# Moving three small jobs between engines in a graph-attention kernel: low part of u, key-block splits, last step of the norm

**Profile.** The page is one execution under the profiler, slowest core; times in us unless marked ns, Lnnn a source line. Parts: engine busy times, 40 slices in busy tenths (PEclk is TensorE's granted clock), DMA queues, the critical chain, the costliest instruction groups (busy, mean ns, idle before and its releaser), DMA issues.

```text
span 261.6 us, 5058 instructions
## 1 busy us (share of the span) xinstructions
PE 252.4 (96%) x1596; PEld 211.9 (81%) x1596; DVE 226.5 (87%) x605; ACT 213.0 (81%) x388; POOL 199.7 (76%) x249
## 2 busy tenths in 40 slices
PE   7998999999999999999999999999999999999990
PEld 7887787878878887888878887887878788787890
DVE  1989878998989899899989889899989989998473
ACT  4599989797998969887997979898898979787620
POOL 5563957559688996979999796879779796949851
PEclk9999999999999999999999999999999999999996
DMA  6989989997799999999899999999998889940112
GB/s 164 329 159 118 277 145 187 109 277 85 131 168 237 160 195 138 147 204 164 174 168 209 158 187 144 168 214 164 194 159 174 107 150 200 99 76 1 44 40 81
DMA packets 30155, 41.23 MB, mean 158 GB/s; under 512 B 1968, under 2 KB 18352, under 8 KB 30128
## 3 DMA queue, kind: packets, MB, share of 16 engines
q0 software_dynamic: 8160, 15.73, 56.1%
q1 hardware_dynamic: 21824, 25.17, 27.8%
q10 hardware_dynamic: 144, 0.00, 0.0%
HBM read 37.75 MB, written 4.19 MB: 160 GB/s over the span
## 4 chain that ended last, share of the span: by engine, by line
PE 92%; DVE 4%; ACT 1%; issue 1%; POOL 1%; DVEq 0%; POOLq 0%
PE turned L587 20%; PE S L558 18%; PE mix L614 10%; PE S L566 9%; PE mix L622 8%; PE mix L620 8%; PE mix L621 8%; PE aux L664 3%; PE mix L506 2%; PE aux L519 2%; PE S L650 1%; DVE masked L899 1%; DVE leaky L873 1%; PE S L614 1%; DVE probsT_lo L958 1%
## 5 line engine op out<-in xcount | busy, mean ns | idle before, releaser
L587 PE MATMUL turned<-ident,probs 128*128 128x128 f32 x512 | 76.6, 273 | 1.0 <-DVE probsT_lo L958 0.6
L587 PEld LDWEIGHTS turned<-ident,probs 128*128 128x128 f32 x512 | 61.5, 140 | 17.8 <-issue 8.5
L781 ACT ACTIVATE probs<-masked,negmax 128x1024 f32<-128x1024 f32 x64 | 73.3, 1146 | 0.1
L773 ACT ACTIVATE leaky<-S 128x896 f32<-128x896 f32 (+7 forms) x63 | 40.8, 647 | 21.0 <-PE S L566 14.7
L958 DVE TENSOR_TENSOR probsT_lo<-turned,probsT_hi 128x512 fp32r<-128x512 f32 x62 | 42.6, 687 | 12.0 <-ACT probsT_hi L792 12.0
L899 DVE CUSTOM_DVE_ANT_0 masked<-leaky,edges,oldmin 128x896 f32<-128x896 f32 (+6 forms) x56 | 50.5, 901 | 1.3
L873 DVE SCALAR_TENSOR_TENSOR leaky<-S,leaky 128x896 f32<-128x896 f32 (+7 forms) x63 | 45.9, 729 | 6.1 <-ACT leaky L773 6.0
L792 ACT CAST probsT_hi<-turned 128x512 fp32r<-128x512 f32 x62 | 37.3, 602 | 10.0 <-PE turned L587 9.6
L396 POOL TENSOR_TENSOR late_lo<-probsT,late_hi 128x512 fp32r<-128x512 f32 x30 | 39.0, 1301 | 2.5
L394 POOL TENSOR_SCALAR late_hi<-probsT 128x512 fp32r<-128x512 f32 x30 | 28.8, 959 | 14.1 <-ACT probsT L792 14.1
L887 DVE CUSTOM_DVE_ANT_0 masked<-S,edges 128x128 f32<-128x128 f32 (+6 forms) x56 | 38.1, 681 | 0.0
(11 more groups left out here) (101 smaller groups left out, 479.7 us busy)
## 6 DMA issues: line engine op xcount, KB each, us to landing
edges<-in_adj_dram POOLq DMA_DIRECT2D x30, 512.0 KB, 7.5
edges<-no_edges SPq DMA_DIRECT2D x28, 512.0 KB, 4.4
out_dram<-normed SPq DMA_DIRECT2D x15, 256.0 KB, 3.7
x_sb<-in_x_dram SPq DMA_DIRECT2D x7, 512.0 KB, 6.2
adj_sb<-in_adj_dram SPq DMA_DIRECT2D x2, 512.0 KB, 7.4
adj_sb<-in_adj_dram SPq DMA_DIRECT2D x1, 1024.0 KB, 9.6
x_sb<-in_x_dram SPq DMA_DIRECT2D x2, 256.0 KB, 3.5
out_dram<-normed SPq DMA_DIRECT2D x2, 128.0 KB, 1.8
```

The costliest lines, as they stand in the source:

```text
L587: mm = nc.tensor.transpose(turned[:, half, k * P:(k + 1) * P], probs[:, t % 2, j * P:(j + 1) * P], ident[:])
L773: nc.scalar.mul(leaky_cols(J, J * P, N), S[:, t % 2, J * P:N], 1.0 / BIG).then_inc(copied, 1)
L781: nc.scalar.activation(probs[:, t % 2], masked[:, t % 2], ACT.Exp, bias=negmax[:, c:c + 1], scale=-1.0, accum_out=rowsum[:, c:c + 1]).then ...
```

**Timings so far.**

| what | value |
|---|---|
| time, median of 3 runs (lowest to highest) | 263.86 us (263.22 to 263.91) |
| the profiled execution: its own time | 263.4 us |
| the profiled execution: its span | 261.6 us |
| TensorE (PE) busy | 252.4 us, 96% |
| VectorE (DVE) busy | 226.5 us, 87% |
| ScalarE (ACT) busy | 213.0 us, 81% |
| GpSimd (POOL) busy | 199.7 us, 76% |
| from 60 to 220 us: PE, DVE, ACT, POOL busy | 160.00, 148.57, 139.07, 136.14 us |
| chain of waits that ended last | TensorE 92%, VectorE 4% |
| L384 POOL `u_lo<-u_sb,u_hi` | 14 times, median 1544 ns |
| L453 POOL `normed<-y,negmean,rstd` | 56 times, median 452 ns |
| L762 ACT `u_sb<-aux,a_sb` | 14 times, median 685 ns |
| L394 and L396 POOL, high and low part of one key block | 30 times each, mean 959 and 1301 ns |

**Task.**

```python
# x: (8, 1024, 128) float32, adj: (8, 1024, 1024) int32 (here 0 or 1)
h = x
e_0 = leaky_relu(einsum('bid,bjd->bij', h * a_0[:, 0], h), negative_slope=0.2)
...                                    # e_1, e_2, e_3 likewise, with a_1, a_2, a_3
scores = where(adj == 1, e_0, -9e15)   # adj == 2, 3, 4 would take e_1, e_2, e_3
alpha = softmax(scores, axis=-1)
x = layernorm(x + einsum('bij,bjd->bid', alpha, h), axis=-1)   # eps 1e-5
```

**Modification.**

- The low part of `u` no longer goes through `u_sb` (ScalarE) and a subtraction on GpSimd. VectorE computes `aux * a - u_hi` in one instruction, after `mask_new` of the step, and `back(g)` waits for this instruction.
- `LATE` goes from 2 to 1: key blocks 1, 2 and 3 of each group, and not only 2 and 3, are split by GpSimd and multiplied as three float32r products; key block 0 alone stays a float32 product. The split of x on GpSimd covers 7 blocks (896 columns), not 6 (768). The order of key blocks changes from 0 1 | 4 5 | 6 7 | 2 3 to 0 4 | 5 6 | 7 1 | 2 3.
- GpSimd computes `shifts = negmean * rstd` for a group, and ScalarE computes `normed` as four activations with that bias and the scale `rstd`, at the end of step 4g+17. Until now GpSimd computed `normed`.

```diff
-    LATE = G // 2
-    MIX_ORDER = (0, 1, 4, 5, 6, 7, 2, 3)
+    LATE = 1
+    MIX_ORDER = (0, 4, 5, 6, 7, 1, 2, 3)
...
-            def norm(g):                                  # GpSimd
+            def prepare_norm(g):
                 b = g % 2
                 find_rstd(g, slice(0, G))
                 pool.wait_ge(norm_step, 3 * g + 3)
-
-                pool.wait_ge(stored[b], 16 * (g // 2) + 16)
-                for k in range(G):
-                    ins = nc.gpsimd.tensor_scalar(normed[:, b, k], y[:, b, k], negmean[:, b, k:k + 1],
-                                                  rstd[:, b, k:k + 1], ALU.add, ALU.mult)
-                ins.then_inc(normed_ready, 1)
+                nc.gpsimd.tensor_tensor(shifts[:, b], negmean[:, b], rstd[:, b], ALU.mult).then_inc(shifts_ready, 1)
...
                 for n, half in x_turned_in(BACK + G * g - 2):     # TensorE, back(g)
-                    pe.wait_ge(u_ready, 2 * n + half - 1)
+                    pe.wait_ge(u_lo_ready, 2 * n + half + 1)
...
+            def norm(g):                                  # ScalarE
+                b = g % 2
+                act.wait_ge(shifts_ready, g + 1)
+                act.wait_ge(stored[b], 16 * (g // 2) + 16)
+                for k in range(G):
+                    ins = nc.scalar.activation(normed[:, b, k], y[:, b, k], ACT.Identity, bias=shifts[:, b, k:k + 1],
+                                               scale=rstd[:, b, k:k + 1])
+                ins.then_inc(normed_ready, 1)
...
                     high_u(n, half)                       # ScalarE, in step(s)
-                    whole_u(n, half)
...
                 if 0 <= s - TURN < T:
                     copy_turned(s - TURN, 1)
+                g, at = divmod(s - NORM - 1, G)
+                if at == 0 and 0 <= g < LAST_G - 1:
+                    norm(g)
...
+            def low_u(n, half):                           # VectorE
+                cols = slice(half * HALF, (half + 1) * HALF)
+                dve.wait_ge(u_hi_ready, 2 * n + half + 1)
+                nc.vector.scalar_tensor_tensor(out=u_lo[:, n % 2, cols], in0=aux[:], scalar=a_sb[:, 0:1],
+                                               in1=u_hi[:, n % 2, cols].bitcast(F32),
+                                               op0=ALU.mult, op1=ALU.subtract).then_inc(u_lo_ready, 1)
...
                     low_h(n, half)                        # VectorE, in step(s), after mask_new(s)
+                for n, half in x_turned_in(s - 1):
+                    low_u(n, half)
                 if 0 <= s - TURN < T - 2:
                     split_low_probs(s - TURN)
```

More of the change, by code:

```diff
@@ L103, in gat_residual_norm @@
         u_lo = sb("u_lo", [P, 2, N], F32R)
-        u_sb = sb("u_sb", [P, HALF])
         x_sb = sb("x_sb", [P, XS, TB, D])
@@ L120, in gat_residual_norm @@
         shift = sb("shift", [P, G])
+        shifts = sb("shifts", [P, 2, G])
         lifted = sb("lifted", [P, CHECKED])
@@ L151, in gat_residual_norm @@
         h_lo_ready = sem("h_lo_ready")
-        u_ready = sem("u_ready")
         u_lo_ready = sem("u_lo_ready")
@@ L183, in gat_residual_norm @@
         norm_step = sem("norm_step")
+        shifts_ready = sem("shifts_ready")
         normed_ready = sem("normed_ready")
@@ L375, in _ @@
             add_edges(STAGED // 2 + 1)
[L377 to L385, removed]
             def split_late(g, k):
@@ L449, in norm @@
                 pool.wait_ge(norm_step, 3 * g + 3)
-                pool.wait_ge(stored[b], 16 * (g // 2) + 16)
-                for k in range(G):
-                    ins = nc.gpsimd.tensor_scalar(normed[:, b, k], y[:, b, k], negmean[:, b, k:k + 1],
-                                                  rstd[:, b, k:k + 1], ALU.add, ALU.mult)
-                ins.then_inc(normed_ready, 1)
+                nc.gpsimd.tensor_tensor(shifts[:, b], negmean[:, b], rstd[:, b], ALU.mult).then_inc(shifts_ready, 1)
             def step(s):
-                for n, half in x_turned_in(s - 2):
-                    if s != G + 3:
-                        split_low_u(n, half)
                 if s < T and s % TB == 5:
@@ L465, in step @@
                     split_late(g, at)
-                if s == G + 2:
-                    split_low_u(1, 1)
                 g, at = divmod(s - NORM, G)
                 if at == 0 and 0 <= g < LAST_G - 1:
-                    norm(g)
+                    prepare_norm(g)
                 if s in (CHECKED + 1, T + 2):
@@ L757, in high_u @@
                               a_sb[:, 0:1]).then_inc(u_hi_ready, 1)
-            def whole_u(n, half):
-                act.wait_ge(u_lo_ready, 2 * n + half)
-                nc.scalar.mul(u_sb[:], aux[:], a_sb[:, 0:1]).then_inc(u_ready, 1)
             def copy_scores(t):
```

**Outcome.** The edit cost 11.7% of the run time.

The changed kernel takes 295.17 us (median of 4 runs, 293.4 to 297.93) where the kernel before takes 263.77 us beside it: a ratio of 1.1169, 95% interval 1.1144 to 1.1194. The ratio leaves out the run of 297.93 us, whose mean granted clock was 0.958, against 0.969 to 0.976 in the other three. The profiled span is 293.6 us, after 261.6 us: 32.0 us more.

A forecast was written before the change was run, and what follows sets the result against it. TensorE, busy without a gap from 60 to 220 us, was taken to bound the kernel. Waits of 10 x 1.5 + 4 x 0.4 = 16.6 us, less up to 1.5 us, gave 279 us, range 270 to 286 us.

The forecast's parts named there:

- TensorE bounds the kernel, and only less work or a new wait can move the end: From 60 to 220 us TensorE is busy without a gap and fills 92% of the chain of waits.
- The turning back waits for the low part of u: At back(g), VectorE's low part of u ends after back began before, costing 0.3 to 0.4 us per half, 14 halves.
- The norm pushes the copy of the scores, and with it all that follows: On ScalarE after its cast, 1.68 us of activations delay back; both waits together 1.5 us in 10 groups, 0.4 in 4.
- The rival: VectorE and ScalarE, busy 93% and 87%, absorb the work; TensorE keeps its saving; about 262 us; chance of faster 0.08.
- The time follows from the sum of waits: Over all groups, 10 x 1.5 + 4 x 0.4 = 16.6 us of waits, less up to 1.5 us, gives about 279 us.
- Up to 1.5 us come back where TensorE isn't held: One float32 key block (0.86 us) becomes three float32r products (0.69 us) in 15 groups; mostly hidden by the wait.
- GpSimd's relief is worth nothing by itself: Taking work off GpSimd gains nothing by itself, since TensorE does not wait for GpSimd.

**Why the prediction was wrong, and where it was right.**

The main cause of the slowdown is a chain that two parts of the change make together. ScalarE does the norm's four activations (1.67 us) between its cast of the turned probabilities and its copy of the scores. VectorE computes the low part of u behind the masks that hang on this copy, and TensorE may turn back only after it. These two parts together, with the key blocks as before, took 291.53 us, 27.8 us more than the kernel before; the low part of u on VectorE alone costs 10.2 us. With the same activations one step later in ScalarE's order the kernel took 280.85 us, 14.3 us less than 295.17, and TensorE's waits for the low part of u fell from 17.6 to 5.7 us. With the norm back on GpSimd it took 278.42 us, and with the low part of u back on its old path 278.94 us. The norm on ScalarE by itself, with the old path of u and the key blocks as before, was not run; with three split blocks and the old path of u it adds 3.2 us.

- **TensorE bounds the kernel, and only less work or a new wait can move the end: right for the kernel before.** Between 60 and 220 us its 160 busy us became 144.11, and the loss is in new waits and in a slower clock.
- **The turning back waits for the low part of u, 0.3 to 0.4 us in each of 14 halves of u: right in mechanism, low in size.** With this part alone put into the kernel before, there were 12 waits, since the first two halves are made before there is a turning back. Each took 0.36 to 0.71 us, 7.5 us in all, and the kernel took 273.95 us, 10.2 us more. The waits behind a mask of 256 columns grew from 0.36 to 0.62 us or more after the first group, where this mask is longer too (1.45 to 1.48 us, after 1.17); those behind a mask of 768 columns grew from 0.52 to 0.66 us or more, which its length (1.04 to 1.45 us) does not explain. The restart after each wait, about 0.2 us by the distances between turnings back, was left out.
- **The norm pushes the copy of the scores, and with it all that follows: right in mechanism, and the sum of the waits is near by luck.** The forecast was 10 x 1.5 + 4 x 0.4 = 16.6 us of waits; measured were 17.6 us. But the single waits were not alike: five of 2.6 us and five of 0.66 us, in turn, where ten of 1.5 us were forecast. In the deep one that was followed the copy came 1.43 us later, and the mask of 768 columns took 1.90 us instead of 1.02. In the shallow ones the mask of 256 columns took 0.48 us where it had taken 1.18 us before, since GpSimd's subtraction was all but over when it began. So two errors of opposite sign, from the length of the masks, nearly cancelled in the sum.
- **The rival, in which VectorE and ScalarE take the new work up in their slack and the time is about 262 us, did not come about.** Slack in an engine's total of work did not help where the order of its work puts the new part in front of what TensorE waits for.
- **The time follows from the sum of waits: this step failed.** The sum of 16.6 us gave 279 us, and 295.17 us was measured. The waits for the low part of u missed by 1.0 us only; about 16 us of the gap lie in what the sum put at nothing or counted as a gain: 5.9 us at the half clock, 2.75 us at the end, 2.6 us of waits for the low part of x, about 3 us of rests such as the restarts, and the 1.5 us that were to come back. The largest of them is what a long wait brings after it. Three of five deep waits were followed by a stretch with TensorE's clock granted at half (1.2 GHz), and the distances between turnings back there were 17.07, 18.37 and 17.15 us instead of 15.55: 5.9 us in all. With two split blocks, two of five waits of 2.5 us were followed by it. In the kernels whose waits at the turning back were all under 1 us, the middle of the kernel kept the whole clock.
- **Up to 1.5 us come back where TensorE isn't held, from the float32 blocks: wrong in sign.** With two split blocks in place of three, in the old order, the otherwise changed kernel took 291.53 us, 3.6 us less. Block 4 now follows block 0 directly, 0.77 us after it (144.04 and 144.81 us), where it came 4.30 us after it before (131.97 and 136.27 us), and needs the low part of x and of the probabilities earlier: two waits of 1.3 us for x. In one undisturbed stretch (144.04 to 145.62 us) the two blocks did take 1.58 us instead of 1.72, so the price of the products was right, and their saving was lost to their new place.
- **The end was left out.** The last norms, on ScalarE in order with copies that others wait for, make the last stretch 2.75 us longer. In the four kernels with the norm on ScalarE this stretch took 15.88 to 17.94 us, in the other four 13.53 to 13.95 us.
- **GpSimd's relief is worth nothing by itself: true of the kernel before, but it is needed for the third split block.** With the blocks alone changed, GpSimd is busy 231.9 us, half of the chain of waits goes through it, and the kernel took 275.75 us.

VectorE's mask is longer when it starts while GpSimd is in a subtraction. In the traces of all eight kernels the mask of 768 columns took 1.02 us in each of 17 places where GpSimd did nothing, or nothing but issue a transfer, in the first 0.8 us of it, and 1.83 to 1.96 us in each of nine places where it started 0.15 to 0.25 us into a subtraction of 1.26 to 1.29 us. What the mask loses goes with what is left of the subtraction, less about 0.2 us: 0.88 us were lost with 1.09 us left, and 0.46 us with 0.67 us left.

This fits the Trainium skill, page "SBUF — State Buffer", section "SBUF: two separate sides". It states that a VectorE operation with two inputs in SBUF and a GpSimd operation that reads SBUF lock each other out of a shared port pair, and that the second one is blocked for as long as the first runs. The trace agrees in kind: the new mask, which reads two SBUF tiles, took 1.90 us when it started 0.18 us after a GpSimd subtraction of 1.27 us, 0.21 us less than the rest of the subtraction and 1.02 us together; and the old mask, which reads PSUM and one SBUF tile, took a mean of 681 ns in both kernels. No run here takes GpSimd's operation away alone, so the cause of the 0.88 us rests on these places in the traces and not on an experiment of its own. That the third split block is not the reason is shown: with two blocks the mask of 768 columns had the same mean, 1535 against 1539 ns.

**What to carry to other kernels.**

Before work is moved to an engine that looks free, follow the buffer that it fills or frees to the next engine that needs it, and look at what stands behind the moved work in the same step; the share of busy time doesn't tell. Here 1.67 us of work in each of 14 groups cost 14.3 us more in front of a copy than the same work one step later. Two changes that each add a small wait can stand in series on one chain, so price them together; and add to long waits of TensorE what the clock can take after them.

**What the runs showed of the hardware that was not expected.**

- A wait of TensorE of 2.62 us, between stretches in which it was busy throughout, brought the half clock: the granted clock was 0.63 from 183 to 184 us, at the end of the wait, and 0.50 in every 1 us window from 184 to 190 us. But it didn't fall at each such wait: after the waits of 2.64 and 2.68 us that ended at 116.39 and 150.26 us it stayed at 1.00, and so it did after a wait of 2.35 us in the kernel with the key blocks alone.
- The same mask of 768 columns on VectorE took from 1.02 us to 1.90 us in one kernel, as the work beside it on GpSimd changed. The difference is more than the low part of u costs (0.74 us). Together with the mask of 256 columns, which became 0.70 us shorter, it makes 1.58 of the 2 us that lie between the long and the short waits.
